# Squares of the next head issued ahead of the sums of the present one, and per-pair steps grouped, in the norm stage of an attention

### Which function is being tuned?

```python
x = layernorm(x + attn(x))            # causal, x: 2048 x 1024 per core
for c in range(6):
    q = ew[c, 0] * (nodes[in_q] @ We[eq] + be[eq])
    k = ew[c, 1] * (nodes[in_k] @ We[ek] + be[ek])
    v = ew[c, 2] * (nodes[in_v] @ We[ev] + be[ev])
    nodes[c] = act_w[c] * mha(q, k, v, Wq[c], Wk[c], Wv[c], Wo[c]) + q
x = layernorm(x + layernorm(nodes[5], ln_g, ln_b))
```

### What does the change do?

In the first half, the square of head idx is issued before the sums and the maximum of head idx - 1, and the squares go by turns to two halves of a buffer; the four banks of sums are one set as before. In the second half, each of the steps (product, square root by logarithm and exponential, clamp, broadcast, negation) is done for all eight pairs before the next step begins. The addition of 1e-30 on VectorE becomes the bias of the logarithm, the eight broadcasts go to eight columns of one bank, and one negation copies them all.

```diff
 
         def attn_norms(pairs_q, heads_k, qh3, kh3, pair_kv, extra_waits=()):
             qcol, kcol, ccol = 40, 56, 72
+            items = [("q", i, qh3, qcol + i) for i in pairs_q] + \
+                    [("k", i, kh3, kcol + i) for i in heads_k]
+            sq_marks = [None] * len(items)
+            mm_marks = [None] * len(items)
             first = True
-            for side, idxs, src3, base in (("q", pairs_q, qh3, 40), ("k", heads_k, kh3, 56)):
-                for i in idxs:
-                    sq = Dmf[:, 0:2048]
-                    gPE.wait(VE)
-                    gSE.wait(VE)
-                    if first:
-                        for s, v in extra_waits:
-                            s.wait(VE, v)
-                        first = False
-                    VE.tensor_tensor(out=sq, in0=src3[:, i, :], in1=src3[:, i, :],
-                                     op=OP.mult)
-                    sev = gEV.n
-                    gEV.wait(TE, sev)
+            for idx, (side, i, src3, cell) in enumerate(items):
+                half = idx % 2
+                sq = Dmf[:, half * 2048:half * 2048 + 2048]
+                gPE.wait(VE)
+                gSE.wait(VE)
+                if first:
+                    for sm, v in extra_waits:
+                        sm.wait(VE, v)
+                    first = False
+                VE.tensor_tensor(out=sq, in0=src3[:, i, :], in1=src3[:, i, :],
+                                 op=OP.mult)
+                sq_marks[idx] = gEV.n
+                if idx >= 1:
+                    j = idx - 1
+                    pj = (j % 2)
+                    sqj = Dmf[:, pj * 2048:pj * 2048 + 2048]
+                    gEV.wait(TE, sq_marks[j])
                     for ns in range(4):
                         bfree(2 + ns, TE)
                         inst = TE.matmul(out=psS[0:1, ns * 512:ns * 512 + 512],
-                                         lhsT=on_b[:, 0:1], rhs=sq[:, ns * 512:(ns + 1) * 512],
+                                         lhsT=on_b[:, 0:1],
+                                         rhs=sqj[:, ns * 512:(ns + 1) * 512],
                                          start=True, stop=True)
                         gPE.inc(inst)
-                    pev = gPE.n
-                    gPE.wait(VE, pev)
+                    mm_marks[j] = gPE.n
+                    gPE.wait(VE, mm_marks[j])
                     VE.tensor_scalar(out=LNwf[0:1, 0:2048], in0=psS[0:1, 0:2048],
                                      scalar1=1.0, scalar2=None, op0=OP.mult,
-                                     op1=OP.max, accum_out=rowb[0:1, base + i:base + i + 1])
+                                     op1=OP.max,
+                                     accum_out=rowb[0:1, items[j][3]:items[j][3] + 1])
                     for ns in range(4):
                         bank_free[2 + ns] = (gEV, gEV.n)
+            j = len(items) - 1
+            pj = j % 2
+            sqj = Dmf[:, pj * 2048:pj * 2048 + 2048]
+            gEV.wait(TE, sq_marks[j])
+            for ns in range(4):
+                bfree(2 + ns, TE)
+                inst = TE.matmul(out=psS[0:1, ns * 512:ns * 512 + 512],
+                                 lhsT=on_b[:, 0:1], rhs=sqj[:, ns * 512:(ns + 1) * 512],
+                                 start=True, stop=True)
+                gPE.inc(inst)
+            gPE.wait(VE, gPE.n)
+            VE.tensor_scalar(out=LNwf[0:1, 0:2048], in0=psS[0:1, 0:2048],
+                             scalar1=1.0, scalar2=None, op0=OP.mult, op1=OP.max,
+                             accum_out=rowb[0:1, items[j][3]:items[j][3] + 1])
+            for ns in range(4):
+                bank_free[2 + ns] = (gEV, gEV.n)
             for pair in pairs_q:
                 kvh = pair_kv(pair)
                 VE.tensor_tensor(out=rowb[0:1, ccol + pair:ccol + pair + 1],
                                  in0=rowb[0:1, qcol + pair:qcol + pair + 1],
                                  in1=rowb[0:1, kcol + kvh:kcol + kvh + 1], op=OP.mult)
-                VE.tensor_scalar(out=rowb[0:1, ccol + pair:ccol + pair + 1],
-                                 in0=rowb[0:1, ccol + pair:ccol + pair + 1],
-                                 scalar1=1e-30, scalar2=None, op0=OP.add, op1=OP.bypass)
-                gEV.wait(SE)
+            gEV.wait(SE)
+            for pair in pairs_q:
                 SE.activation(out=rowb[0:1, ccol + pair:ccol + pair + 1],
-                              in_=rowb[0:1, ccol + pair:ccol + pair + 1], func=AF.Ln)
+                              in_=rowb[0:1, ccol + pair:ccol + pair + 1], func=AF.Ln,
+                              bias=sc_fm[0:1, 42:43])
                 gSE.wait(SE, gSE.n)
                 SE.activation(out=rowb[0:1, ccol + pair:ccol + pair + 1],
                               in_=rowb[0:1, ccol + pair:ccol + pair + 1], func=AF.Exp,
                               scale=0.5)
-                gSE.wait(VE)
+            gSE.wait(VE)
+            for pair in pairs_q:
                 VE.tensor_scalar(out=rowb[0:1, ccol + pair:ccol + pair + 1],
                                  in0=rowb[0:1, ccol + pair:ccol + pair + 1],
                                  scalar1=-40.0, scalar2=0.0, op0=OP.add, op1=OP.max)
-                gEV.wait(TE)
-                bfree(6, TE)
-                TE.matmul(out=psY[:, 0:1], lhsT=on_f[0:1, :],
+            gEV.wait(TE)
+            bfree(6, TE)
+            for pair in pairs_q:
+                TE.matmul(out=psY[:, pair:pair + 1], lhsT=on_f[0:1, :],
                           rhs=rowb[0:1, ccol + pair:ccol + pair + 1],
-                          start=True, stop=True)
-                gPE.inc(TE.last)
-                gPE.wait(VE)
-                VE.tensor_scalar(out=negC[:, pair:pair + 1], in0=psY[:, 0:1],
-                                 scalar1=-1.0, scalar2=None, op0=OP.mult, op1=OP.bypass)
-                bank_free[6] = (gEV, gEV.n)
+                          start=(pair == pairs_q[0]), stop=(pair == pairs_q[-1]))
+            gPE.inc(TE.last)
+            gPE.wait(VE)
+            VE.tensor_scalar(out=negC[:, 0:len(pairs_q)], in0=psY[:, 0:len(pairs_q)],
+                             scalar1=-1.0, scalar2=None, op0=OP.mult, op1=OP.bypass)
+            bank_free[6] = (gEV, gEV.n)
 
         def attn_unit(pair, h_kv, qb, qh3, kh3, vh_fn, ctx_dst, causal, negC_col,
                       first_exp_waits=(), rscale=None, prev_finish=None, r_bf=None,
```

### Where does the old version spend its time?

The page is one execution under the profiler, slowest core; times in us unless marked ns, Lnnn a source line. Parts: engine busy times, 40 slices in busy tenths (PEclk is TensorE's granted clock), DMA queues, the critical chain, the costliest instruction groups (busy, mean ns, idle before and its releaser), DMA issues.

```text
span 8083.9 us, 68178 instructions; the slowest of 8 cores (8019.8 to 8083.9 us)
## 1 busy us (share of the span) xinstructions
PE 5711.7 (71%) x22250; PEld 2157.5 (27%) x22250; DVE 1768.6 (22%) x2627; ACT 2472.6 (31%) x2138; POOL 128.0 (2%) x161
## 2 busy tenths in 40 slices
PE   7355668577795777966777957779767788556554
PEld 3111223122341222422223412224322233212111
DVE  2433221211113111131111231112221112321233
ACT  1123302345222443214541124431134421133322
POOL 0000000000000000000000000000000000000000
PEclk7578878799896998978998969989879999678777
DMA  3010032010220011320002300022201023000000
GB/s 74 12 29 26 16 79 42 6 20 12 68 53 16 11 21 37 74 52 10 17 11 61 91 16 11 11 47 73 52 6 21 11 47 94 16 11 16 26 26 21
DMA packets 112506, 271.79 MB, mean 34 GB/s; under 512 B 5216, under 2 KB 30112, under 8 KB 112182
## 3 DMA queue, kind: packets, MB, share of 16 engines
q0 software_dynamic: 98768, 224.67, 12.4%
q1 hardware_dynamic: 13414, 42.76, 1.6%
HBM read 286.55 MB, written 67.11 MB: 44 GB/s over the span
## 4 chain that ended last, share of the span: by engine, by line
PE 53%; ACT 20%; DVE 12%; issue 9%; DMA 4%; DVEq 1%; ACTq 0%; SPq 0%; POOLq 0%; POOL 0%
PE psS L57 26%; PE psA L57 20%; ACT Dm L57 16%; ACT rowb L57 4%; DVE Dm L57 4%; PE psY L57 4%; PE psM L57 3%; DVE rowb L57 3%; DVE LNw L57 3%; DMA A<-nsc 1%; DVE psS L57 1%; DMA x1w<-x 1%; DVE mask_sb L57 1%; DVE x1w L57 1%; DMA B<-x1b 1%
## 5 line engine op out<-in xcount | busy, mean ns | idle before, releaser
L57 ACT ACTIVATE Dm<-psS,negC 128x2048 bf16<-128x2048 f32 x848 | 1668.3, 1967 | 2081.8 <-PE psS L57 1886.9
L57 PE MATMUL psS<-A,B 128*128 128x512 bf16 x3392 | 941.1, 401 | 409.7 <-ACT Dm L57 387.2
L57 PE MATMUL psA<-Dm,Wb 128*128 128x512 bf16 (+1 forms) x2624 | 677.4, 418 | 98.1 <-DVE Dm L57 81.3
L57 DVE CAST mask_sb<-rowb 1x512 bf16<-1x512 f32 x192 | 79.7, 415 | 2923.1 <-ACT rowb L57 2923.1
L57 PE MATMUL psY<-Dm,Cv 128*128 128x512 bf16 x1696 | 504.0, 425 | 264.9 <-DVE Dm L57 218.8
L57 PE MATMUL psA<-Dm,Cv 128*128 128x512 bf16 x1696 | 502.1, 424 | 261.8 <-DVE Dm L57 218.9
L57 PE MATMUL psM<-Dm,on_b 128*1 128x512 bf16 x1808 | 539.4, 417 | 163.6 <-ACT Dm L57 160.2
L57 PE MATMUL psS<-Dm,Wb 128*128 128x512 bf16 (+1 forms) x2624 | 605.2, 385 | 0.0
L57 PEld LDWEIGHTS psS<-A,B 128*128 128x128 bf16 x3392 | 320.3, 99 | 1043.1 <-issue 904.5
L57 PE MATMUL psA<-Dm,on_b 128*1 128x512 bf16 (+1 forms) x1712 | 496.7, 416 | 8.0 <-DVE Dm L57 8.0
L57 PE MATMUL psS<-Dm,on_b 128*1 128x512 bf16 x424 | 195.8, 615 | 422.3 <-DVE Dm L57 422.3
(11 more groups left out here) (122 smaller groups left out, 3909.5 us busy)
## 6 DMA issues: line engine op xcount, KB each, us to landing
A<-nsc POOLq DMA_DIRECT2D x18, 2048.0 KB, 18.4
Wb<-ffn_We POOLq DMA_DIRECT2D x15, 2048.0 KB, 15.2
qsp<-Dm SPq DMA_DIRECT2D x6, 4096.0 KB, 24.9
Dm<-qsp POOLq DMA_DIRECT2D x24, 1024.0 KB, 10.8
nsc<-x1w POOLq DMA_DIRECT2D x20, 1024.0 KB, 8.8
x1w<-x POOLq DMA_DIRECT2D x32, 512.0 KB, 3.6
B<-x1b POOLq DMA_DIRECT2D x8, 2048.0 KB, 17.3
Wb<-ffn_Wv POOLq DMA_DIRECT2D x6, 2048.0 KB, 23.8
```

The source lines that it names most:

```text
L57: r = f(*a, **k)
```

### How fast was the old version?

| what | value |
|---|---|
| time before, median of 2 runs | 8271.28 us (8260.83 to 8281.72) |
| the profiled execution's own time | 8085.05 us |
| span of its slowest core | 8083.9 us |
| PE (matmul) busy | 5711.7 us (71%) |
| ACT busy | 2472.6 us (31%) |
| DVE busy | 1768.6 us (22%) |
| mean granted TensorE clock, slowest core | 0.833 |
| granted clock, 6935 to 7047 us (in the last norm stage) | 0.50 |
| granted clock, 7047 to 7140 us (attention behind it) | 0.87 |

### What happened to the run time?

New time over old: 0.9745, so faster.

The kernel became faster: the ratio of its time to that of the kernel before is 0.9745, with a 95% interval of 0.9729 to 0.9761. The median fell from 8271.28 to 7933.24 us. These medians also hold executions in which a die was granted a lower clock and took longer, while the ratio, and the times and spans in the experiments, leave such executions or dies out. What is left took 8038 to 8046 us before and 7834 to 7842 us after; 2.55% of 8045 us is 205 us.

A forecast was written before the change was run, and what follows sets the result against it. The prediction took the norm stages before the seven attentions as a chain without overlap that each attention waits for. Savings of 133 us (squares) and 45 us (grouping), 178 us together, brought 8271 us to 8095 us, range 8035 to 8165 us.

The forecast's parts named there:

- The square fits into the wait, so nothing of it shows: Norm stage, first half: the next head's 1.23 us square runs during VectorE's 2.32 us wait for TensorE's sums.
- 4.60 us a head, so 1.34 us less, 133 us in all: Norm stages, first half: sum and reduction still alternate, 2.32 + 2.28 us instead of 5.94 us, saved on 99 heads.
- Grouping saves 6.4 us a stage, 45 us in all: Norm stages, second half: eight pairs in batches take 14.8 us instead of 21.2 us, over seven stages.
- The granted clock in the norm stage stays at its lower level: Last norm stage: clock stays at 0.50; at full clock each sum of four would lose up to 0.9 us more.
- The strongest way to be wrong, that with shorter rests the granted clock elsewhere falls by 4%: Outside the norm stages: TensorE's 5712 busy us grow by some 230 us, time near 8320 us; no separate chance given.
- The sum of 178 us, 2.1%: Whole kernel: 133 us from squares plus 45 us from grouping, giving 8095 us against 8271 us.

The follow-up runs named there:

- the four kernels of the experiments: Ratios to the kernel before: first half alone 0.981, second half alone 0.996, change with sums awaiting next square 0.992; change with every square twice, spans 7905 and 7909 us.

### Why was the prediction right, and where its terms were off?

The main cause of the gain is that the square of the next head, 1.23 us on VectorE, runs while TensorE sums the present head, and so is no longer a link of the chain that goes from reduction to reduction. With the whole change in place but the sums made to wait for the next head's square, the seven stages' first halves took 628.6 us instead of 484.7 us, as long as before the change (627.9 us). That is 144 of the 195 us that the norm stages gained. The Trainium skill, "Trainium Architecture — The Big Picture", section "What this means for kernel authors", says that a matmul on TensorE does not hold up VectorE unless a semaphore stands between them. The traces agree: with TensorE made to wait for the next head's square, a head takes 5.94 us and not 4.50 us.

- **The square fits into the wait, so nothing of it shows.** Right. VectorE waited 2.32 us for the sums before the change; after it, 0.88 us is left beside the square. With every square done twice, the extra one of 1.23 us showed with 0.65 us only.
- **4.60 us a head, so 1.34 us less, 133 us in all.** Right in mechanism, 10 us short in size: it became 4.50 us, and 99 x 1.44 = 143 us, which is what the first halves lost (627.9 to 484.7 us). The prediction took over the 2.32 us from the end of a square to the next reduction. Released by a reduction, that stretch is 2.21 us (from the end of the accumulator's read-out at 6724.60 us to the next reduction at 6726.81 us), since TensorE starts 0.15 us after the read-out that now releases it, where it had started 0.25 us after the square.
- **Grouping saves 6.4 us a stage, 45 us in all.** Right in mechanism; it was 51.5 us with the whole change, and 51.4 us with the second half put in alone. The estimate for a stage was 14.8 us and the stage took 14.0 us. The term that was off is the eight matmuls: put at 4.7 us (eight times the 0.55 us given for one is 4.4 us), they took 3.71 us from their start to the negation. Each of these float32 matmuls is two instructions in the trace; back to back, the sixteen take 3.54 us, 0.44 us a matmul. In the other direction, the sixteen activations took 5.96 us up to the first clamp instead of 5.6 us: with its bias read from memory the logarithm takes 293 ns, where it had taken 202 ns with fixed numbers, as the exponential still does. The Trainium skill, "ScalarE: Activation LUTs", section "What ACT_TABLE_LOAD costs", gives about 93 ns for each [128, 1] operand read through a pointer. The 91 ns of this trace, for a single value, agree.
- **The granted clock in the norm stage stays at its lower level.** Right: 0.51 over the last norm stage, before and after, and the 424 matmuls of the sums took 615 ns each on average in both. The gain owes nothing to a faster TensorE there.
- **The strongest way to be wrong, that with shorter rests the granted clock elsewhere falls by 4%.** It did not. Outside the norm stages the granted clock, worked out from the cores' mean clocks and the 0.51 of the stages, was 0.875 before and 0.879 after, and the cores took 7254 us before and 7238 us after.
- **The sum of 178 us, 2.1%.** It was 17 us short: the 10 us of the squares and the 6.5 us of the grouping, both named above. The stages gave 777.5 - 582.8 = 195 us, and the measured 2.55% is 205 us, with an interval from 192 to 218 us; the stages alone account for it within that interval. (The prediction took its 2.1% from 8271 us; 2.55% of that leaves 8060 us, inside its range of 8035 to 8165 us.) The 17 us less outside the stages are not explained by the change: the four kernels of the experiments spent 7242 to 7254 us there, and not in the order of their stages' lengths. The kernel with every square twice has stages of 652 us and spends 7254 us outside, as much as the kernel before with 777 us. The 17 us are also little more than the 13 us by which the span of the kernel before varied from execution to execution at the same granted clock. Whether some of them belong to the change stays open.

### What carries over to other kernels?

When two engines hand work back and forth over one set of buffers, read the wait of each from the timeline: work of the waiting engine that needs nothing from the other is free if it is issued ahead of the wait and is shorter than it, and the rest is bounded by the links that stay, here sum and reduction (2.21 + 2.28 us). Such a change needs a wait that names the older piece of work: one wait on the newest counter value gave all of it back. It also needs a second buffer for the work issued ahead, which no run here left out. Chains of tiny operations over several engines gain from doing each step for all items before the next: eight rounds of 2.65 us became 14.0 us. Count the operations that go away as well, for they gave more than half of it: of the 7.3 us that a stage saved, 2.3 us were the eight additions, which the bias of the logarithm took over and which would not have needed the grouping, 2.0 us were seven negations, since one does for all eight pairs, and about 3 us came from clamps and matmuls following one another without a hand-over to another engine. This is read from the timelines; no run here took the parts away one by one.

### What did the runs show of the hardware that was not expected?

- The time from a releaser's end to TensorE's start was not the same for two releasers: the first matmul started 0.25 us after the end of a 128 x 2048 square (before), and 0.15 us after the end of an accumulator's read-out (after, and with every square twice). Why is open.
- A float32 matmul of one column, two instructions in the trace, took 0.55 us alone and 0.44 us in a row of eight, with the granted clock at its lower level in both.
- Cores with the same program and like data differ by up to 35 us outside the norm stages in one execution (7222 to 7257 us after the change, at nearly equal stages of 581.5 to 583.9 us). A gain of under half a per cent is read more safely from the stage that it acts on than from the span.
